# Input stage of a graph layer: who makes the two f16 halves of a row, two groups of slots, three stores a group, and tables made after the last row

**Trace summary.** How to read it: one execution, slowest core, us unless ns; L and a number is a source line. 1 busy time by engine, 2 the same in 40 slices (tenths; PEclk the granted TensorE clock), 3 DMA queues, 4 the chain that set the end, 5 groups by cost and what they waited for, 6 DMA issues and landing times.

```text
span 2464.9 us, 41722 instructions
## 1 busy us (share of the span) xinstructions
PE 1925.4 (78%) x9589; PEld 1194.8 (48%) x9590; DVE 1145.2 (46%) x3187; ACT 561.3 (23%) x1270; POOL 1692.3 (69%) x1759
## 2 busy tenths in 40 slices
PE   2599988888688877786899999877764543679998
PEld 1255555555355555553455555443332211368886
DVE  6444444434377777775655555443322221252221
ACT  5544433333122222221222222111110000101110
POOL 4577777777777777775777777777777777264442
PEclk9999999989799999987999999887876665789999
DMA  5444444444444444443455545454444333235551
GB/s 175 136 125 121 126 124 121 120 119 122 121 137 132 131 134 134 134 128 106 154 174 158 172 148 174 137 164 125 151 126 132 115 115 105 97 138 167 166 167 64
DMA packets 155421, 332.58 MB, mean 135 GB/s; under 512 B 35285, under 2 KB 89527, under 8 KB 155349
## 3 DMA queue, kind: packets, MB, share of 16 engines
q0 software_dynamic: 85824, 248.21, 34.4%
q10 hardware_dynamic: 42630, 58.35, 6.8%
q1 hardware_dynamic: 26898, 25.33, 3.3%
HBM read 273.97 MB, written 58.72 MB: 135 GB/s over the span
## 4 chain that ended last, share of the span: by engine, by line
POOL 34%; PE 28%; issue 16%; DVE 11%; DMA 3%; DVEq 3%; POOLq 2%; ACT 2%; SPq 0%; ACTq 0%
POOL big L686 34%; PE bank L526 8%; PE bank L1687 8%; PE bank L1455 4%; PE bank L1675 2%; DVE S L856 1%; DMA mbuf<-qT_d 1%; PE bank L1461 1%; DVE m_s L984 1%; POOLq L683 1%; PE bank L1610 1%; DVE m_t L978 1%; POOL big L696 1%; DVE res L1014 1%; PE bank L1485 1%
## 5 line engine op out<-in xcount | busy, mean ns | idle before, releaser
L686 POOL DMA_INDIRECT big<-xh_d,edges x782 | 772.9, 988 | 243.6 <-issue 231.3
L686 POOL DMA_INDIRECT big<-hh_d,edges x782 | 750.1, 959 | 256.9 <-issue 231.5
L1455 PE MATMUL bank<-big,S 128*128 x1960 | 591.1, 427 | 249.0 <-SPq L596 237.1
L856 DVE SCALAR_TENSOR_TENSOR S<-edges,tv,iota 128x512 f16<-128x512 f16 x490 | 365.2, 753 | 430.0 <-PE bank L1455 289.9
L1455 PEld LDWEIGHTS bank<-big,S 128*128 128x128 f16 x1960 | 204.1, 104 | 535.8 <-issue 393.0
L1453 PE MATMUL bank<-ones,S 128*128 128x1 f16 x980 | 166.8, 170 | 72.3 <-SPq L596 55.4
L526 PE MATMUL bank<-turned,x1T 128*128 128x512 f32 x392 | 194.4, 618 | 0.0
L707 POOL DMA_INDIRECT out_dram<-big,node_s x56 | 56.8, 1014 | 145.1 <-DVE big L1189 139.0
L1383 ACT ACTIVATE x1T<-bank 128x256 f32<-128x256 f32 x49 | 18.9, 385 | 527.9 <-PE bank L1461 527.8
L1453 PEld LDWEIGHTS bank<-ones,S 128*128 128x128 f16 x980 | 96.0, 98 | 86.9 <-SPq L596 67.3
L1189 DVE SCALAR_TENSOR_TENSOR big<-bank,prob_s,res 128x256 f32<-128x256 f32 x56 | 27.1, 484 | 179.3 <-PE bank L1689 179.3
(11 more groups left out here) (228 smaller groups left out, 2927.0 us busy)
## 6 DMA issues: line engine op xcount, KB each, us to landing
hx_d<-mbuf ACTq DMA_DIRECT2D x49, 512.0 KB
big<-xh_d,edges POOLq DMA_INDIRECT x782
big<-hh_d,edges POOLq DMA_INDIRECT x782
big<-in_fwd_dram SPq DMA_DIRECT2D x8, 1024.0 KB, 6.1
xh_d<-big SPq DMA_DIRECT2D x49, 128.0 KB, 2.2
qT_d<-abuf ACTq DMA_DIRECT2D x49, 128.0 KB
hh_d<-HL ACTq DMA_DIRECT2D x49, 128.0 KB
mbuf<-qT_d ACTq DMA_DIRECT2D x49, 128.0 KB
```

What stands on the lines that cost most here:

```text
L686: e.indirect_dma_start(G[:, r, n % SC, :], None, table, bass.IndirectOffsetOnAxis(ap=srcx[:, n:n + 1], axis=0)).then_inc(d_g[r], 16)
L856: VI.done(e.scalar_tensor_tensor(S[:, walk.u, :, :], dst[:, bass.ds(c * SC, SC)].unsqueeze(2).to_broadcast([P, SC, P]), tv[:, bass.ds(k, 1 ...
L1455: ins = e.matmul(AGG[:], S[:, walk.u, j, :], G[:, bass.ds(slot, 1), j, :].rearrange("p a c -> p (a c)"), start=False, stop=False, skip_gro ...
```

**Old kernel.**

| what | value |
|---|---|
| median of 3 runs | 2472.18 us (2470.21 to 2474.44) |
| span of the profiled execution | 2464.9 us |
| busy: PE, DVE, ACT, POOL | 1925.4, 1145.2, 561.3, 1692.3 us |
| instructions | 41722 |
| memory traffic | 135 GB/s over the span |

**Task.**

```python
edge_index = jnp.stack([src, dst])
xn = _layernorm(x, axis=-1)
x = x + _L0_gnn_ref(xn, edge_index, ...) + _L0_mix_ref(xn[None], ...)[0]
x = x + _L0_ffn_ref(_layernorm(x, axis=-1)[None], ...)[0]

def _sage_conv(x, src, dst, Wl, bl, Wr):
    msg = x[src]
    agg = jax.ops.segment_sum(msg, dst, num_segments=N_NODES)
    cnt = jax.ops.segment_sum(jnp.ones((src.shape[0],), dtype=x.dtype), dst, num_segments=N_NODES)
    mean = agg / jnp.maximum(cnt, 1.0)[:, None]
    return mean @ Wl.T + bl + x @ Wr.T
h = jax.nn.relu(_sage_conv(x, src, dst, W1l, b1, W1r))
out = _sage_conv(h, src, dst, W2l, b2, W2r)
```

**Modification.** High halves: DVE makes those of tiles 0 to 3 of a group (`high`, one instruction with two per-row scalars), ACT those of tiles 4 to 6. Low halves: all on POOL. The halves get two groups of slots, `xb` six slots of its own (`XBS`), both in ring slots that the first gathers do not use. SP stores two or three tiles with one DMA, three DMAs a group (four in the last). DVE's order in a group becomes: four highs, statistics of the next group, copies of odd tiles among 0 to 3, `scales` of the next group, small tables (`extras`), the other copies. The first three tiles have a load semaphore of their own. The tables of walks 1 and 2, `tv` and `free_words` move behind the last copy; `s_free` is waited for at the ninth group of gathers instead of the first, `s_tab` is given after them. POOL runs three steps of the bias table ahead of its first low. Remainders `% 64`, `% 256` and `% 2` in the walks become masks. `item_counts` and `frees` are the old lines under a name.

```diff
@@ -52,8 +52,11 @@
...
-LOW_POOL = (0, 1, 2, 3, 4)
+LAST_STORED = [(0, 2), (2, 4), (4, 6), (6, GROUP)]
+HIGH_DVE = 4
+XBS = 6
 X_FIRST = 4
+FIRST = 3
...
@@ -278,8 +281,16 @@
...
-        xhl = late.bitcast(F16).rearrange("p (a c) -> p a c", c=2 * C)[:, 0:GROUP, :]
-        xb = Gf[:, GROUP * C:2 * GROUP * C].rearrange("p (t c) -> p t c", c=C)
+        inflow = big[:, XN + 3 * SC * C:]
...
+        xhl = inflow.bitcast(F16).rearrange("p (a c) -> p a c", c=2 * C)[:, 0:2 * GROUP, :].rearrange("p (g s) c -> p g s c", g=2)
+        xb = inflow[:, 2 * GROUP * C:(2 * GROUP + XBS) * C].rearrange("p (t c) -> p t c", c=C)
...
+        def halves(i):
+
+            g, u = divmod(i, GROUP)
+            row = xhl[:, g % 2, GROUP - 1 - u, :]
+            return row[:, 0:C], row[:, C:2 * C]
...
@@ -452,7 +464,7 @@
...
-                self.t, self.last = self.kept(self.w % 64, TILES - 1), None
+                self.t, self.last = self.kept(self.w & 63, TILES - 1), None
...
@@ -469,7 +481,7 @@
...
-                self.last = self.kept((self.w >> (6 + self.u)) % 2, 1)
+                self.last = self.kept((self.w >> (6 + self.u)) & 1, 1)
...
@@ -551,7 +563,7 @@
...
-                        e.dma_start(res[:, t, :], x[rows(t), :]).then_inc(d_x[g], 16)
+                        e.dma_start(res[:, t, :], x[rows(t), :]).then_inc(d_x0 if 0 < t <= FIRST else d_x[g], 16)
...
@@ -571,14 +583,10 @@
...
-                for n, (a, b) in enumerate(STORED):
-                    on_pool = sum(u in LOW_POOL for u in range(b))
-                    if any(u in LOW_POOL for u in range(a, b)):
-                        e.wait_ge(p_low, g * len(LOW_POOL) + on_pool)
-                    if any(u not in LOW_POOL for u in range(a, b)):
-                        e.wait_ge(v_low, g * (GROUP - len(LOW_POOL)) + b - on_pool)
-                    for u in range(a, b):
-                        e.dma_start(xh_d[rows(g * GROUP + u), :], xhl[:, u, :]).then_inc(d_xst[n], 16)
+                for a, b in STORED if g + 1 < TILES // GROUP else LAST_STORED:
+                    e.wait_ge(p_low, g * GROUP + b)
+                    e.dma_start(xh_d[rows(g * GROUP + b - 1).start:rows(g * GROUP + a).stop, :].rearrange("(s p) c -> p s c", p=P),
+                                xhl[:, g % 2, GROUP - b:GROUP - a, :]).then_inc(d_xst[g % 2], 16)
...
@@ -651,29 +659,34 @@
...
-            rest_step(0)
-            rest_step(1)
+            for n in range(3):
+                rest_step(n)
             for i in range(TILES):
                 g, u = divmod(i, GROUP)
-                if u in LOW_POOL:
-                    e.wait_ge(a_hi, i + 1)
-                    e.tensor_tensor(xhl[:, u, C:2 * C], xb[:, u, :], xhl[:, u, 0:C], ALU.subtract).then_inc(p_low, 1)
-                elif u == GROUP - 1 and g < 6:
-                    rest_step(g + 2)
+                e.wait_ge(a_xn, i + 1)
+                if u < HIGH_DVE:
+                    e.wait_ge(v_hi, g * HIGH_DVE + u + 1)
+                else:
+                    e.wait_ge(a_hi, g * (GROUP - HIGH_DVE) + u - HIGH_DVE + 1)
+                hi, low = halves(i)
+                e.tensor_tensor(low, xb[:, i % XBS, :], hi, ALU.subtract).then_inc(p_low, 1)
+                if u == 1 and g < 5:
+                    rest_step(g + 3)
             e.sem_inc(s_gb2, 1)
...
-                    for u in range(len(STORED)):
-                        e.wait_ge(d_xst[u], 16 * (STORED[u][1] - STORED[u][0]) * (TILES // GROUP))
+                    e.wait_ge(d_xst[1], 16 * len(STORED) * 3)
+                    e.wait_ge(d_xst[0], 16 * (len(STORED) * 3 + len(LAST_STORED)))
                     e.wait_ge(pe_norm, TILES)
-                    e.wait_ge(s_free, 1)
...
+                    if c == RING and layer == 0:
+                        e.wait_ge(s_free, 1)
...
@@ -745,39 +758,49 @@
...
-            def moments(g):
-                e.wait_ge(d_x[g], X_IN)
+            def stats(g):
                 for i in range(g * GROUP, (g + 1) * GROUP):
-                    e.bn_stats(st6[:, i, :], res[:, i, :]).then_inc(v_st, 1)
+                    if i == 0:
+                        order = [*range(1, GROUP), 0]
+                    t = order[i] if g == 0 else i
+                    if i == 0:
+                        e.wait_ge(d_x0, 16 * FIRST)
+                    if i == (FIRST if g == 0 else g * GROUP):
+                        e.wait_ge(d_x[g], X_IN - (16 * FIRST if g == 0 else 0))
+                    e.bn_stats(st6[:, t, :], res[:, t, :]).then_inc(v_st, 1)
+                e.wait_ge(v_st, (g + 1) * GROUP)
                 for i in range(g * GROUP, (g + 1) * GROUP):
-                    e.wait_ge(v_st, i + 1)
                     e.bn_aggr(mv[:, i, :], st6[:, i, :]).then_inc(v_var, 1)
                 e.wait_ge(v_var, (g + 1) * GROUP)
+
+            def scales(g):
                 of = slice(g * GROUP, (g + 1) * GROUP)
                 e.wait_ge(a_sd, g + 2)
                 step(e.reciprocal(rstd[:, of], sd[:, of]))
                 e.scalar_tensor_tensor(shift[:, of], mv[:, of, 0], -1.0, rstd[:, of], ALU.mult, ALU.mult).then_inc(v_scale, 1)
...
+            def high(i):
+                e.tensor_scalar(halves(i)[0], res[:, i, :], rstd[:, i:i + 1], shift[:, i:i + 1], ALU.mult, ALU.add).then_inc(v_hi, 1)
...
+            def item_counts():
+                e.wait_ge(d_edges, 32)
...
+            def frees():
...
@@ -808,35 +831,54 @@
...
-            for g in range(TILES // GROUP):
-                if g + 1 < TILES // GROUP:
-                    moments(g + 1)
+            def extras(g):
+
+                if g == 0:
+                    item_counts()
+                    step(e.tensor_copy(dst, dsti))
+                    e.sem_inc(v_dst, 1)
                 if g == 1:
                     e.wait_ge(d_bias, 16 * 6)
                     step(e.tensor_tensor(bias_f[:, C:2 * C], bias_f[:, C:2 * C], b2_f[:], ALU.add))
                     split_gb(0)
                 if g == 2:
+                    split_gb(1)
...
+                if g == 3:
                     table_start()
...
+                if g == 4:
+                    table_steps(0)
                 if g == 5:
...
+            def turned_odd(g, a, b):
+                for i in range(g * GROUP + a, g * GROUP + b):
                     if i % 2:
...
+            stats(0)
+            scales(0)
+            for g in range(TILES // GROUP):
+                e.wait_ge(v_scale, g + 1)
+                if g > 1:
+                    e.wait_ge(d_xst[g % 2], 16 * len(STORED) * (g // 2))
+                for u in range(HIGH_DVE):
+                    high(g * GROUP + u)
+                if g + 1 < TILES // GROUP:
+                    stats(g + 1)
+                turned_odd(g, 0, 4)
+                if g + 1 < TILES // GROUP:
+                    scales(g + 1)
+                extras(g)
+                turned_odd(g, 4, GROUP)
+            for n in (1, 2):
+                table_steps(n)
+                table_starts(n)
+            step(e.tensor_scalar(tv[:], tf, -float(P), float((TILES - 1) * P), ALU.mult, ALU.add))
+            frees()
+            e.sem_inc(s_tab, 1)
...
@@ -1231,23 +1273,22 @@
...
-                if g:
-                    e.wait_ge(pe_norm, i - GROUP + 1)
-                    if u in LOW_POOL:
-                        e.wait_ge(p_low, (g - 1) * len(LOW_POOL) + LOW_POOL.index(u) + 1)
-                    else:
-                        e.wait_ge(v_low, (g - 1) * (GROUP - len(LOW_POOL)) + u - len(LOW_POOL) + 1)
-                    stored = [n for n, (a, b) in enumerate(STORED) if a <= u < b][0]
-                    e.wait_ge(d_xst[stored], g * 16 * (STORED[stored][1] - STORED[stored][0]))
-                e.activation(xb[:, u, :], res[:, i, :], ACT.Identity, scale=rstd[:, i:i + 1], bias=shift[:, i:i + 1]).then_inc(a_xn, 1)
-                e.activation(xhl[:, u, 0:C], res[:, i, :], ACT.Identity, scale=rstd[:, i:i + 1], bias=shift[:, i:i + 1]).then_inc(a_hi, 1)
+                if i >= XBS:
+                    e.wait_ge(pe_norm, i - XBS + 1)
+                    e.wait_ge(p_low, i - XBS + 1)
+                of = {"scale": rstd[:, i:i + 1], "bias": shift[:, i:i + 1]}
+                e.activation(xb[:, i % XBS, :], res[:, i, :], ACT.Identity, **of).then_inc(a_xn, 1)
+                if u >= HIGH_DVE:
+                    if g > 1 and u == HIGH_DVE:
+                        e.wait_ge(d_xst[g % 2], 16 * len(STORED) * (g // 2))
+                    e.activation(halves(i)[0], res[:, i, :], ACT.Identity, **of).then_inc(a_hi, 1)
                 if u == 5 and g + 1 < TILES // GROUP:
                     spread(g + 1)
...
```

More of the change, by code:

```diff
@@ L779, in _ @@
-            e.sem_inc(s_free, 1)
+            def high(i):
+                e.tensor_scalar(halves(i)[0], res[:, i, :], rstd[:, i:i + 1], shift[:, i:i + 1], ALU.mult, ALU.add).then_inc(v_hi, 1)
+            def item_counts():
+                e.wait_ge(d_edges, 32)
```

(16 more changed lines are left out.)

51 lines of the change are left out of this document (12 added, 39 removed).

**Forecast.** POOL's issuing of gathers was taken to bound both gather stages, everything after moving with the first gather. That gather at 77.2 us instead of 95.11 gave 2472.2 - 17.9 = 2454.3, say 2454 us; 8 in 10 for 2446 to 2465 us.

**After the run.** The kernel now needs 0.66% less time.

The changed kernel took 2454.99 us (median of four runs, 2451.78 to 2459.12) against 2471.95 beside it: a ratio of 0.9934, with a 95% interval of 0.9919 to 0.9950: 17 us less by the medians, 16.3 by the ratio. Its profiled execution took 2453.61 us, 1.8 more than its span; the spans before and after differ by 13.1 us.

What follows compares the result with a forecast made beforehand.

Steps and rivals of the forecast that it cites:

- Who paces the input stage: Input stage: DVE has the longest work per group, 6.7 us without small tables, against ACT 6.3 at most.
- four highs at 1.36 us a group: Input stage, DVE: each high starts 0.34 us after the last, as the seven statistics did.
- rival (1): Input stage: DVE's highs and POOL's lows lock each other out, 10 us more, total 2464 us; chance 0.18.
- the row of 411 ns: DVE's nearest instruction to a high, 411 to 414 ns in at least half of 49 cases, though beside gathers.
- the shifts with their reciprocals: Input stage, DVE, per group: reciprocal 0.23 us to the shift, and the shift 0.58 us on average.
- the six instructions of the bias split: Input stage, DVE: two halves of 2.0 and 2.1 us, plus 2.4 us for POOL being busy beside them.
- the turned copies: Input stage, DVE: 3.5 a group at 0.40 us each, 1.4 us.
- The end of the stage: Last group: POOL's seven lows follow DVE's highs to 74.4 us; ACT's last high ends earlier, at 72.3.
- the forecast's own test: Gather stages: the forecast is wrong if POOL begins to wait for PE for more than 1 us.
- all that comes after the first gather moves with its start: Gather stages: they last as long as POOL needs to issue, so an earlier first gather, 17.9 us, shortens the total.
- rival (3): Gather stages: masks make each item dearer; at 0.11 to 0.30 us an item the gain is gone; chance 0.03.
- The 7.3 us that I took to lie around the span: Whole kernel: profiled span 2464.9 us against a median of 2472.2; the 7.3 us difference was taken as unchanged.

Runs made afterwards that it cites:

- experiments 4: Changed kernel with two high halves a group on DVE and five on ACT, instead of four and three: ratio 0.9927 to the kernel before.
- 8: Changed kernel with three highs a group on DVE, all seven in the last group, small tables behind the last turned copy: ratio 0.9914 to the kernel before.
- 6: Changed kernel with one group of slots for the halves, each group's first high waiting for the previous group's stores: ratio 1.0008 to the kernel before.
- experiment 3: Changed kernel with the three small tables still between groups moved behind the last turned copy: ratio 0.9932 to the kernel before.
- experiment 2: Kernel before the change with only the masks in place of the remainders: ratio 0.9994 to the kernel before.
- runs 9: Changed kernel with 104 do-nothing instructions on DVE ahead of its first loop of the second gather stage: ratio 0.9918 to the kernel before.
- 10: Changed kernel with 30 do-nothing instructions on DVE ahead of its first loop of the second gather stage: ratio 0.9959 to the kernel before.
- experiment 5: Changed kernel with the later walks' tables computed four times and the first gather held until they are done: 2503 us, ratio 1.0129 to the kernel before.
- run 12: Changed kernel with the later walks' tables computed four times, gathers not held, and 38 do-nothing instructions on DVE: ratio 0.9957 to the kernel before.

**Why the prediction came out right.**

**Who paces the input stage: right.** DVE has the longest work per group (57.7 of 61.9 us busy), experiments 4 and 8 shorten the stage by taking work from it, 6 shows that the second group of slots is what takes stores out of the loop. The first gather came at 75.5 us for a forecast of 77.2, the last shift at 64.6 for 66.5, PE's first mixing matmul 3.9 us behind the first gather for 2 to 6.

**Several terms were off and cancel.** I put four highs at 1.36 us a group; they took 1.74 or 2.08, because in each group one or two, 12 of the 28, start beside a low of POOL. Each of the twelve waited its low out. So rival (1) had the mechanism right, by the sign that I gave for it (0.6 to 1.0 us beside lows); the row of 411 ns, for which I set it aside, lies beside gathers. It cost 4.4 us over seven groups and not the 10 of rival (1), because the first two or three highs of a group start before POOL has a low to make. The Trainium skill (SBUF — State Buffer, Who interferes with whom) says that a DVE instruction in a two-port mode and GpSimd's exclude each other, the one that comes second blocked for the other's whole instruction. The trace agrees if the highs are such instructions, in 12 cases of 12. From start to start, the 24 highs ahead of the last shift took 11.3 us for my 8.2. Against that stand four terms that I put too high: the shifts with their reciprocals 3.0 for 4.9 us, the six instructions of the bias split 5.4 for 6.5 with their 2.4 us of contention, the turned copies 6.7 for 7.8, and the hand-overs, 1.1 us, which hardly show. That they come out at 64.6 for 66.5 us together is luck.

**The end of the stage: wrong engine.** I let POOL's lows follow DVE's highs to 74.4 us and put ACT's last high at 72.3. It ended at 72.1, and the lows, waiting for it, at 72.9. The sum is hardly touched, but what to do next is: in experiment 3 DVE's last highs gained 2.5 us and ACT passed on 1.7.

**The gather stages: the forecast's own test failed.** It said that it is wrong if POOL begins to wait for PE for more than 1 us; POOL waited up to 2.2 us, and its delay was 5.3 us in all. The step that failed is that all that comes after the first gather moves with its start. It moved, but the instructions rearranged ahead of DVE's loops also moved the loops' code (with the masks alone nothing of the kind showed), and two jumps back stood still for it. That was no term of the sum, and neither a wait, nor an engine's load, nor a transfer named there could have shown it. It explains the part of the 7 us that is delay for PE, 4.6, and not all of that: without standstills 1.7 to 3.7 us of delay were left. The masks cost no time (experiment 2), so rival (3) falls, in the form I gave it.

**Why the total fits all the same.** 19.6 us less to the first gather and 7.0 more in the second stage are 12.6; the ratio says 16.3, with 12.4 to 20.0 as its interval, and forecast were 17.9. The 7.3 us that I took to lie around the span were 1.8, as in all four runs of the changed kernel; the rest is that the profiled execution of before was some 5 us under the median. Its tail was short, 351.9 us, where the other traces have 354 to 357. That the remaining 3.7 us have a cause of their own is not shown. So the two stages together gave 12.6 us of the 17.9 forecast, and that the total came within 2 us of it is in part luck.

**What to carry to other kernels.**

Find the engine with the longest work per group once transfers are out of the loop, and look at the last group by itself: another engine may end it. Before a median is taken as proof that two engines do not hinder each other, split the instructions by whether the other one was running when they began. Give a store that buffers wait for its landing time under the loads beside it, not that of the last, lonely one. And count instructions, not only their time: when a loop's gain goes missing in a stage that was not touched, look for idle time put to "issue" at the loop's jump and at the packets of the instruction queue, and shift the code by some do-nothing instructions before explaining it otherwise.

**What the runs showed of the hardware.**

**Code that is loaded anew.** Where a loop of DVE lies in its program was worth 10 us of 2470 between two kernels that differ in nothing else (runs 9 and 10), by standstills right behind a jump back, of 2.1 to 4.6 us each over all runs. In experiment 5, with 44 such jumps, the stage was 29 us longer, of which 13 are waits for PE. The Trainium skill (Runtime: NRT & Kernel Launch, Instruction fetch mechanics) says that a taken branch whose target is outside the two pages held forces a fetch before execution goes on; the standstills at the jumps and the added packets agree with it. It speaks of blocks of 16 KiB, where this trace has 0.53 MB in 65 packets, 8.2 KB each. Which places of a loop are bad was not settled: with 0, 30 and 104 do-nothing instructions ahead of it the first loop stood still, stood still longer and did not, and the second loop did so only in experiment 5, with 66 more table instructions ahead, and not in run 12, with these 66 and 38 that do nothing. These runs don't let one foresee a good place; they show that it has to be tried.

**DVE beside GpSimd.** A high on DVE (128x256, f32 in SBUF to f16 in SBUF, two per-row scalars) that began while GpSimd subtracted ended 0.15 us behind that subtraction in 12 of 12 cases, and took 0.40 to 0.41 us in the 16 others. Statistics and copies out of PSUM that began beside the same subtractions, 18 and 12 of them, took 0.40 to 0.42 us as elsewhere.
